# Matmuls without a reader in the prologue of a two-layer attention kernel

## Chip, cores and metric

One core of a Trainium2 chip runs the kernel. The metric is the device time of one execution in microseconds (us), the median over several runs; lower is better.

## What is computed

Two layers, each a self-attention block over an image x of shape 8 x 256 x 32 x 32 (8 images, 256 channels, 1024 positions, 8 heads of 32 channels). The second layer has the same form with its own weights.

```python
xn = _group_norm(x, gamma, beta)                       # 32 groups of 8 channels
qkv = jnp.einsum('bchw,oc->bohw', xn, w_qkv) + b_qkv[None, :, None, None]
qkv = qkv.reshape(b, nh, 3 * hd, s)
q, k, v = (qkv[:, :, :hd], qkv[:, :, hd:2 * hd], qkv[:, :, 2 * hd:])
m = jnp.einsum('bhcs,bhct->bhst', q * scale, k * scale)
m = jax.nn.softmax(m, axis=-1)
a = jnp.einsum('bhst,bhct->bhcs', m, v)
out = jnp.einsum('bchw,oc->bohw', a.reshape(b, c, h, w), w_proj) + b_proj[None, :, None, None]
return x + out
```

## The kernel before

The work is cut into 32 slots: 2 layers x 8 images x 2 groups of four heads. A slot has 64 units; a unit is one 128 x 512 tile of scores for one head, computed twice on TensorE. Once by `scores_for_max` (line 424) into one of three PSUM banks `ps_m`, where VectorE reduces it to row maxima (`max_unit`, line 728), and once by `scores_t` (line 397), transposed and with the negated maximum as an added row, into one of three banks `ps_t`, from which ScalarE takes the exponential (line 646). The max computation runs 40 units ahead of the other (`AHEAD`). Scores are single-pass matmuls of 512 columns; to keep their precision q and k are split into a high part (ScalarE, line 665) and a low part (VectorE, `qk_low`, line 746), which DMAs stack into 96 rows of `qs` and `ks`. The other matmuls have plain float32 operands: each appears in the trace as two weight loads and two matmul records. GpSimd adds up tiles of exponentials for the softmax sums (line 897).

All order is written out by hand. Each engine runs its own list, and semaphores join them. The part that matters here is the prologue, ahead of the first slot. TensorE's list there:

- wait for the constant matrix `group` (`loaded`), then `group_stats(0, ps_v)` (line 496), a matmul of four columns that averages statistics over channel groups. It waits for VectorE (`mv_summed`). Behind it ScalarE (`gm`), GpSimd (seven small steps) and ScalarE (line 678) turn the statistics into the normalised image `xn`.
- wait for the weights and `xn`, then four q and k projections of two matmuls each (`project_qk`, line 473, 16 records), `group_stats(1, ps_v)`, and four v projections (`project_v`, line 481, 32 records).
- the first 40 max units, numbered w = 0 to 39. Unit w may start when VectorE has finished unit w - 3 (`max_bank_free`). Behind units 6, 14, 22 and 30 (`w % MAX_GROUP == START_QK`) stands one projection of the second slot, two matmuls and four records into `ps_d`.

VectorE's list in that last part is 40 reductions, a small reduction `neg_max` behind every eighth (line 737), and `qk_low` behind units 10, 18, 26 and 34. Then the slots begin, in which `scores_t` and `scores_for_max` alternate, and from unit 11 on pairs of `weighted_values` (line 445) stand between them.

Of the kernel before, what the change touches and what calls it, by code (L numbers as in the profile page):

```python
# [36 lines left out]
P = 128  # L37
CT = C // P
HG = HEADS // CT
NT = S // P  # L40
HALF = 512
# [4 lines left out]
KROWS = 3 * HD  # L46
# [8 lines left out]
MAX_GROUP = HG * NH  # L55
# [10 lines left out]
START_QK, START_LOW = 6, 2  # L66
# [11 lines left out]
def pooled_in(half):  # L78

    return POOLED if half < END else POOLED_END[half - END]  # L80
# [38 lines left out]
def max_unit_at(n, u):  # L119

    w = AHEAD + u
    return (n, w) if w < UNITS else (n + 1, w - UNITS)
# [26 lines left out]
def dense_at(u, later=0):  # L149

    v = u - later - DENSE_AT[0]
    step, part = divmod(v, 2 * HG)
    if part not in (0, DENSE_AT[1] - DENSE_AT[0]):
        return None, None
    return step, int(part > 0)

def attention_layers(nc, x, w_qkv, w_proj, pars, bias_v, bias_proj, group_in, out):
    nc.disable_value_cache = True  # L160
    ctx = ExitStack()
    with ctx:
        def sb(name, shape, dt=F32):
            return ctx.enter_context(nc.sbuf_tensor(name, shape, dt))

        def bank(name):
            return ctx.enter_context(nc.psum_tensor(name, [P, HALF], F32))
# [12 lines left out]
        group = sb("group", [P, P])  # L180
# [17 lines left out]
        qs = [sb(f"qs{b}", [P, HG, S], F32R) for b in range(2)]  # L198
        ks = [sb(f"ks{b}", [P, HG, S], F32R) for b in range(2)]
# [11 lines left out]
        ps_t = [bank(f"ps_t{b}") for b in range(RING)]  # L211
# [175 lines left out]
        def _(pe):  # L387
# [13 lines left out]
            def max_bank_free(place):  # L401

                if place >= RING:
                    kind, number = MAX_RING[place - RING]
                    if kind == "max":

                        pe.wait_ge(max_done, number + 1)
                    else:

                        pe.wait_ge(norm_done, number + 1)  # L410

            def scores_for_max(slot_n, slot_qk, u):

                n, w = max_unit_at(slot_n, u)
                b = slot_qk if w >= AHEAD else 1 - slot_qk
                hf, h, t, kf = w // (NT * HG), w // MAX_GROUP % HG, w // NH % (NT // NH), w % NH
                if w % MAX_GROUP == 0 and hf == 0:

                    pe.wait_ge(staged[h], 16 * STAGE_DMAS * (n + 1))

                place = MAX_PLACE["max", UNITS * n + w]
                max_bank_free(place)
                c = hf * HALF + t * P
                pe.matmul(ps_m[place % RING][:, :], qs[b][0:KROWS, h, c:c + P],  # L424
                          ks[b][0:KROWS, h, kf * HALF:(kf + 1) * HALF],
                          start=True, stop=True).then_inc(sm_ready, 1)
# [22 lines left out]
            def sums(half, tiles, first=True, last=True):  # L449

                place = MAX_PLACE["sums", half]
                if first:
                    max_bank_free(place)
                for k, t in enumerate(tiles):
                    if t == POOLED_TILES:

                        pe.wait_ge(pool_added, added(half, pooled_in(half) - 1))
                    else:

                        pe.wait_ge(exp_done, HG * (NT * half + t + 1))
                    tile = acc[half % NH] if t < 0 else tile_of(half, t)
                    for h in range(HG):
                        mm = pe.matmul(ps_m[place % RING][HD * h:HD * (h + 1), :], ones[:, :], tile[:, h, :],  # L464
                                       start=first and k == 0, stop=last and k == len(tiles) - 1)
                if last:
                    mm.then_inc(sum_ready, 1)

            def project_qk(g, parity, r, kt, bank=ps_d):

                which, hf = r // NH, r % NH
                c = which * C + g * P
                mm = pe.matmul(bank[:, :], wq[:, kt, c:c + P], xn[parity][:, kt, hf * HALF:(hf + 1) * HALF],  # L473
                               start=(kt == 0), stop=(kt == CT - 1))
                if kt == CT - 1:
                    mm.then_inc(qk_ready, 1)
# [16 lines left out]
            def group_stats(j, bank):  # L493

                pe.wait_ge(mv_summed, j + 1)
                mm = pe.matmul(bank[:, 0:2 * CT], group[:, :], channel_mv[:, :, :], start=True, stop=True)
                mm.then_inc(gm_ready, 1)

            def dense(s, u, first, has_next, has_second):
# [30 lines left out]
                elif has_second:  # L530
# [16 lines left out]
                    project_qk(s.g, 1 - s.v, r, part)  # L547
                elif not has_next and LAST_OUT <= step < LAST_OUT + CT:
                    piece = step - LAST_OUT
                    if part == 0:  # L550
# [5 lines left out]
            def slot(s, first=False, has_next=True, has_second=True, has_third=True):  # L556
                prev = None if first else Slot(s.n - 1, s.j - (1 - s.g), (s.phase + 3) % 4)
                for u in range(UNITS):
# [5 lines left out]
                    for half in range(max(0, NH * s.n - 1), NH * s.n + 1):  # L564
                        if summed_at(half) == (s.n, u):
                            sums(half, (*range(pooled_in(half), NT), POOLED_TILES))
                    if not has_next and u == LAST_SUMS_AT:
                        sums(HALVES - 1, (*range(POOLED_END[-1], NT - 2), POOLED_TILES), last=False)
# [17 lines left out]
                        project_out(CT + 1, 0, last_bank)  # L586

            pe.wait_ge(loaded, 16)
            group_stats(0, ps_v)  # L590

            pe.wait_ge(weights, 32)
            pe.wait_ge(wproj_loaded, 16)
# [12 lines left out]
            pe.wait_ge(v_done, 4)  # L606
            for w in range(AHEAD):
                scores_for_max(-1, 1, w - AHEAD + UNITS)
                if w % MAX_GROUP == START_QK and w // MAX_GROUP < 4:
                    r = w // MAX_GROUP  # L610
                    if r:

                        pe.wait_ge(qkl_done, 4 + r)
                    for kt in range(CT):
                        project_qk(1, 0, r, kt)
# [103 lines left out]
        def _(dve):  # L719
# [31 lines left out]
            def v_out(j, parity, r, bank=ps_d):  # L751

                dve.wait_ge(v_ready, 4 * j + r + 1)
                dve.tensor_tensor(v[parity][:, 2 * r:2 * r + 2, :], bank[:, :].rearrange("p (t c) -> p t c", t=2),
                                  bv[:, :].rearrange("p (t c) -> p t c", t=2), ALU.add).then_inc(v_done, 1)
# [33 lines left out]
            def project_out(j, piece, bank=ps_d):  # L789
                hf, ct = piece // CT, piece % CT  # L790
                if piece == 0:

                    dve.wait_ge(res_loaded, 48 * (j + 1))

                dve.wait_ge(proj_ready, 4 * j + piece + 1)
                r = res[:, NH * ct + hf, :]
                dve.scalar_tensor_tensor(out=r, in0=bank[:, :], scalar=bp[:, ct:ct + 1], in1=r,  # L797
                                         op0=ALU.add, op1=ALU.add).then_inc(proj_done, 1)

            def slot(s, first=False, has_next=True, has_second=True, has_third=True):  # L800
                for u in range(UNITS):
                    step, part = dense_at(u, LATER)
                    if part == 1 and 0 <= step < 4:
                        if s.g == 0 and not first:
                            project_out(s.j - 1, step)
                        if s.g == 1 and has_second:
                            v_out(s.j + 1, 1 - s.v, step)
                    if part == 1 and not has_next and LAST_OUT <= step < LAST_OUT + CT:
                        project_out(s.j, step - LAST_OUT)
                    step, part = dense_at(u, 2 * LATER)  # L810
# [113 lines left out]
MV_STEPS = 4  # L924
GN_STEPS = 7
LAST_OUT = 5
LAST_SUMS_AT = 59
LAST_KT0_AT = 60
STATS_BEFORE = 6
# [43 lines left out]
```

## Time and profile before

| | |
|---|---|
| median of 3 runs | 2108.15 us (2107.35 to 2112.71) |
| profiled execution | 2116.79 us, of which the span is 2115.0 us |
| TensorE busy | 2080.4 us, 98% |
| GpSimd busy | 1781.6 us, 84% |
| VectorE busy | 1699.9 us, 80% |
| ScalarE busy | 1248.6 us, 59% |
| mean granted TensorE clock | 0.993 |

### The profile page before, as it was taken

How to read it: one execution, taken by the hardware profiler on the slowest of the kernel's cores; microseconds unless marked ns; L12 is line 12 of the kernel's file. 1: busy time of each engine (PE TensorE's matmuls, PEld its weight loads, DVE VectorE, ACT ScalarE, POOL GpSimd, SP SyncE). 2: the span in 40 equal slices, each digit the busy share in tenths (PEclk: the TensorE clock that was granted, in tenths of full speed). 3: DMA queues.
4: the chain of work that ended last, by engine and by line, in shares of the span. 5: the costliest groups of instructions: out<-in, count | busy, mean ns of one | idle time of the engine just before them, and what ended most of it. 6: DMA issues, size and time to landing. Idle time of an engine off the chain costs nothing.

```text
span 2115.0 us, 31151 instructions
## 1 busy us (share of the span) xinstructions
PE 2080.4 (98%) x10568; PEld 1148.4 (54%) x10568; DVE 1699.9 (80%) x2896; ACT 1248.6 (59%) x2321; POOL 1781.6 (84%) x565
## 2 busy tenths in 40 slices
PE   6999999999999999999999999999999999999998
PEld 3455555555555555555555555555555555556543
DVE  4788888888888888888888888888887888888882
ACT  1456656565565665656556566565656656566554
POOL 2598888898888988988988888988889889889885
PEclk9899999999999999999999999999999999999999
DMA  4332233422234332244422334232343322433211
GB/s 125 61 88 48 59 88 81 100 56 68 59 81 101 76 77 52 58 100 101 100 40 62 86 81 100 58 73 58 75 100 81 80 50 52 100 81 81 49 32 40
DMA packets 208525, 156.40 MB, mean 74 GB/s; under 512 B 166512, under 2 KB 166640, under 8 KB 208368
## 3 DMA queue, kind: packets, MB, share of 16 engines
q1 hardware_dynamic: 207792, 152.84, 31.9%
q10 hardware_dynamic: 576, 1.57, 0.3%
q8 instruction: 85, 1.39, 0.3%
q14 instruction: 72, 0.59, 0.1%
HBM read 36.32 MB, written 16.78 MB: 25 GB/s over the span
## 4 chain that ended last, share of the span: by engine, by line
PE 93%; DVE 3%; SPq 1%; ACT 1%; issue 1%; DMA 1%; POOL 0%; ACTq 0%; DVEq 0%; POOLq 0%
PE ps_t L397 24%; PE ps_v L445 21%; PE ps_m L424 21%; PE ps_d L473 11%; PE ps_m L464 6%; PE ps_d L488 5%; PE ps_d L481 5%; DVE raw_max L728 2%; ACT pt L646 1%; SPq L304 1%; SPq L294 1%; PE ps_m L473 0%; PE ps_m L481 0%; DMA qs<-neg_max 0%; DMA par<-pars_dram 0%
## 5 line engine op out<-in xcount | busy, mean ns | idle before, releaser
L646 ACT ACTIVATE pt<-ps_t 128x512 f32<-128x512 f32 x2048 | 1122.0, 598 | 804.0 <-PE ps_t L397 796.1
L728 DVE TENSOR_REDUCE raw_max<-ps_m 128x1 f32<-128x512 f32 x2048 | 1338.1, 686 | 301.2 <-PE ps_m L424 299.0
L897 POOL TENSOR_TENSOR acc<-acc,pt 128x2048 f32<-128x2048 f32 x315 | 1441.7, 4577 | 42.9 <-ACT pt L646 1.0
L424 PE MATMUL ps_m<-ks,qs 96*128 96x512 f32 x2048 | 990.1, 484 | 7.4 <-DVE raw_max L728 5.0
L397 PE MATMUL ps_t<-qs,ks 97*128 97x512 f32 x2048 | 843.2, 413 | 1.9 <-ACT pt L646 1.1
L397 PEld LDWEIGHTS ps_t<-qs,ks 97*128 97x128 f32 x2048 | 390.1, 191 | 371.3 <-issue 224.6
L897 POOL TENSOR_TENSOR acc<-pt 128x2048 f32<-128x2048 f32 x64 | 293.0, 4579 | 238.6 <-ACT pt L646 238.6
L445 PE MATMUL ps_v<-pt,v 128*32 128x512 f32 x4096 | 492.4, 598 | 0.0
L424 PEld LDWEIGHTS ps_m<-ks,qs 96*128 96x128 f32 x2048 | 390.5, 191 | 178.6 <-DVE raw_max L728 100.9
L473 PE MATMUL ps_d<-xn,wq 128*128 128x512 f32 x500 | 263.4, 610 | 10.0 <-ACT xn L678 5.7
L445 PEld LDWEIGHTS ps_v<-pt,v 128*32 128x32 f32 x4096 | 113.6, 109 | 259.2 <-issue 183.3
L488 PE MATMUL ps_d<-att,wp 128*128 128x512 f32 x252 | 129.1, 592 | 2.0 <-DVE att L786 2.0
L481 PE MATMUL ps_d<-wq,xn 128*128 128x256 f32 x488 | 125.2, 378 | 0.0
L473 PEld LDWEIGHTS ps_d<-xn,wq 128*128 128x128 f32 x500 | 96.2, 195 | 40.3 <-issue 10.4
L481 PEld LDWEIGHTS ps_d<-wq,xn 128*128 128x128 f32 x488 | 92.3, 189 | 17.1
L775 DVE STREAM_TRANSPOSE turned<-ps_m 128x512 f32<-128x512 f32 x64 | 45.9, 717 | 40.6 <-PE ps_m L464 38.9
L464 PE MATMUL ps_m<-pt,ones 128*32 128x512 f32 x552 | 73.8, 611 | 0.2
L464 PE MATMUL ps_m<-acc,ones 128*32 128x512 f32 x512 | 66.6, 592 | 0.0
L746 DVE SCALAR_TENSOR_TENSOR stage_ql<-ps_d,par,stage_qh 128x512 fp32r<-128x512 f32 x63 | 47.3, 751 | 13.3 <-ACT stage_qh L665 13.3
L665 ACT ACTIVATE stage_qh<-ps_d,par 128x512 fp32r<-128x512 f32 x63 | 43.0, 682 | 23.5 <-DMA ks<-stage_kh 13.7
L488 PEld LDWEIGHTS ps_d<-att,wp 128*128 128x128 f32 x252 | 47.9, 191 | 14.0 <-DVE att L786 2.7
L797 DVE SCALAR_TENSOR_TENSOR res<-ps_d,bp,res 128x512 f32<-128x512 f32 x63 | 46.8, 742 | 9.2 <-PE ps_d L488 9.2
(52 smaller groups left out, 537.5 us busy)
## 6 DMA issues: line engine op xcount, KB each, us to landing
qs<-stage_qh SPq DMA_DIRECT2D x256, 128.0 KB, 2.4
ks<-stage_kh SPq DMA_DIRECT2D x248, 128.0 KB, 2.4
qs<-stage_ql SPq DMA_DIRECT2D x128, 128.0 KB, 2.5
qs<-neg_max SPq DMA_DIRECT2D x1024, 0.5 KB, 2.0
ks<-stage_kl SPq DMA_DIRECT2D x124, 128.0 KB, 2.4
xn<-x_dram SPq DMA_DIRECT2D x16, 512.0 KB, 4.6
res<-x_dram SPq DMA_DIRECT2D x16, 512.0 KB, 4.5
between<-res SPq DMA_DIRECT2D x32, 256.0 KB, 2.3
```

Of the source, the lines that this page charges most:

```text
L397: pe.matmul(ps_t[(UNITS * s.n + u) % RING][:, :], ks[s.qk][0:KROWS + 1, h, t * P:(t + 1) * P], qs[s.qk][0:KROWS + 1, h, hf * HALF:(hf + 1) ...
L424: pe.matmul(ps_m[place % RING][:, :], qs[b][0:KROWS, h, c:c + P], ks[b][0:KROWS, h, kf * HALF:(kf + 1) * HALF], start=True, stop=True).the ...
L445: mm = pe.matmul(ps_v[HD * h:HD * (h + 1), :], v[s.v][:, t, c:c + HD], tile_of(half, t)[:, h, :], start=(t == 0), stop=(t == NT - 1))
L464: mm = pe.matmul(ps_m[place % RING][HD * h:HD * (h + 1), :], ones[:, :], tile[:, h, :], start=first and k == 0, stop=last and k == len(til ...
L473: mm = pe.matmul(bank[:, :], wq[:, kt, c:c + P], xn[parity][:, kt, hf * HALF:(hf + 1) * HALF], start=(kt == 0), stop=(kt == CT - 1))
L481: mm = pe.matmul(bank[:, t * C:(t + 1) * C], xn[parity][:, kt, (2 * r + t) * P:(2 * r + t + 1) * P], wq[:, kt, 2 * C:3 * C], start=(kt == ...
L488: mm = pe.matmul(bank[:, :], wp[:, kt, ct * P:(ct + 1) * P], att[:, kt, hf * HALF:(hf + 1) * HALF], start=(kt == 0), stop=(kt == CT - 1))
L646: act.activation(tile_of(half, t)[:, h, :], ps_t[(UNITS * s.n + u) % RING][:, :], ACT.Exp, scale=SCALE).then_inc(exp_done, 1)
L728: dve.tensor_reduce(raw_max[:, e % 2, t, kf:kf + 1], ps_m[MAX_PLACE["max", UNITS * n + w] % RING][:, :], AX.X, ALU.max)\
L746: dve.scalar_tensor_tensor(out=lo[:, cols], in0=bank[:, :], scalar=par[:, parity, 4 + 2 * which + g:5 + 2 * which + g], in1=hi[:, cols].bi ...
L797: dve.scalar_tensor_tensor(out=r, in0=bank[:, :], scalar=bp[:, ct:ct + 1], in1=r, op0=ALU.add, op1=ALU.add).then_inc(proj_done, 1)
L897: pool.tensor_tensor(acc[hf][:, :, :], a[:, :, :], tile_of(half, t)[:, :, :], ALU.add).then_inc(pool_added, 1)
```

## The change

TensorE's list in the prologue gets matmuls whose results nobody reads. `keep_busy(n)` issues n float32 matmuls of 128 columns, `group` times `group`, into `ps_t[0]`: five between the wait for `group` and `group_stats(0)`, and 18 right behind it. Of the first 40 max units, each but those with `w % 8 == 6` is followed by a second score matmul of 96 rows and 512 columns into `ps_t[0]`, 35 in all. None of them waits on or signals a semaphore of its own. `ps_t[0]` is first used by `scores_t` of the first slot. Nothing is removed and nothing else is moved.

```diff
+            def keep_busy(count):
+
+                for _ in range(count):
+                    pe.matmul(ps_t[0][:, 0:P], group[:, :], group[:, :], start=True, stop=True)
+
             pe.wait_ge(loaded, 16)
+            keep_busy(BUSY[0])
             group_stats(0, ps_v)
+            keep_busy(BUSY[1])
 
             pe.wait_ge(weights, 32)
             pe.wait_ge(wproj_loaded, 16)
...
             for w in range(AHEAD):
                 scores_for_max(-1, 1, w - AHEAD + UNITS)
+                if w % MAX_GROUP != START_QK:
+                    c = w % NT * P
+                    pe.matmul(ps_t[0][:, :], qs[0][0:KROWS, 0, c:c + P], ks[0][0:KROWS, 0, 0:HALF],
+                              start=True, stop=True)
                 if w % MAX_GROUP == START_QK and w // MAX_GROUP < 4:
...
 LAST_OUT = 5
+BUSY = 5, 18
```

## Rows read from the trace of the kernel before

**Rows 1.** The page: span, TensorE's busy time, and the chain by engine.

```profile
span 2115.0 us, 31151 instructions
...
PE 2080.4 (98%) x10568; PEld 1148.4 (54%) x10568; DVE 1699.9 (80%) x2896; ACT 1248.6 (59%) x2321; POOL 1781.6 (84%) x565
...
PE 93%; DVE 3%; SPq 1%; ACT 1%; issue 1%; DMA 1%; POOL 0%; ACTq 0%; DVEq 0%; POOLq 0%
```

**Rows 2.** Timeline of the start: start us, us, engine line op, [idle before, releaser].

```profile
9.78 0.56 PE L496 MATMUL ps_v<-channel_mv,group 128*128 128x4 f32 x2 [9.78 <-DVE channel_mv L767]
...
16.09 3.75 PE L473 MATMUL ps_d<-xn,wq 128*128 128x512 f32 x4 [5.74 <-ACT xn L678]
...
21.34 0.33 PEld L473 LDWEIGHTS ps_m<-xn,wq 128*128 128x128 f32 x1 [0.52 <-issue]
...
22.04 0.19 PEld L473 LDWEIGHTS ps_m<-xn,wq 128*128 128x128 f32 x1 [0.36 <-issue]
```

**Rows 3.** Chain of work, start to first score: start us, us, what.

```profile
9.78 0.58 PE ps_v L496 x2
...
16.09 3.75 PE ps_d L473 x4
19.84 6.22 PE ps_m L473 x12
26.06 0.12 PE ps_v L496 x2
26.18 1.83 PE ps_d L481 x8
28.01 5.19 PE ps_m L481 x24
33.23 0.70 DVE v L754
```

**Rows 4.** DMA issues up to 35 us: landing of the constant matrix.

```profile
group<-group_dram SPq DMA_DIRECT2D x1, 64.0 KB, 4.6
```

**Rows 5.** Timeline: the issue of that DMA, and the two small matmuls at full clock.

```profile
2.11 0.43 SPq L315 DMA_DIRECT2D group<-group_dram x1
...
25.90 0.28 PE L496 MATMUL ps_v<-channel_mv,group 128*128 128x4 f32 x2
```

**Rows 6.** TensorE by stretches, 40 to 76 us: stretch, length, busy, granted clock, DMA.

```profile
41.00:42.00 1.00, 0.82 (x2) 1.00 0.08 1
42.00:43.00 1.00, 0.90 (x2) 0.67 0.11 1
...
49.00:50.00 1.00, 0.78 (x3) 0.91 0.00 0
...
51.00:52.00 1.00, 0.45 (x1) 1.00 0.10 1
...
53.00:54.00 1.00, 1.00 (x2) 0.50 0.00 0
...
75.00:76.00 1.00, 1.00 (x4) 0.50 0.40 70
```

**Rows 7.** Chain of work, 37 to 79 us, with the four projections among the scores.

```profile
37.56 1.72 PE ps_d L473 x4
...
40.27 0.16 DVE neg_max L737
40.43 1.79 DVE raw_max L728 x3
42.23 0.66 DVE stage_ql L746
...
44.33 3.41 PE ps_d L473 x4
...
52.71 3.41 PE ps_d L473 x4
...
61.19 3.41 PE ps_d L473 x4
...
65.79 0.17 DVE neg_max L737
```

**Rows 8.** Timeline, VectorE's reductions behind each of the four projections, with their idle time.

```profile
39.55 0.69 DVE L728 TENSOR_REDUCE raw_max<-ps_m 128x1 f32<-128x512 f32 x1 [0.76 <-PE ps_m L424]
...
48.21 0.69 DVE L728 TENSOR_REDUCE raw_max<-ps_m 128x1 f32<-128x512 f32 x1 [2.93 <-PE ps_m L424]
...
56.39 0.69 DVE L728 TENSOR_REDUCE raw_max<-ps_m 128x1 f32<-128x512 f32 x1 [2.44 <-PE ps_m L424]
...
65.06 0.69 DVE L728 TENSOR_REDUCE raw_max<-ps_m 128x1 f32<-128x512 f32 x1 [2.93 <-PE ps_m L424]
...
66.29 1.89 DVE L728 TENSOR_REDUCE raw_max<-ps_m 128x1 f32<-128x512 f32 x3 [0.34 <-DVE neg_max L737]
...
68.75 3.07 DVE L728 TENSOR_REDUCE raw_max<-ps_m 128x1 f32<-128x512 f32 x5
...
71.86 0.16 DVE L737 TENSOR_REDUCE neg_max<-raw_max 128x4 fp32r<-128x8 f32 x1
```

**Rows 9.** Timeline, the first slot's matmul pairs, at the lower and the full clock.

```profile
73.24 0.63 PE L397 MATMUL ps_t<-qs,ks 97*128 97x512 f32 x1
...
73.67 0.63 PE L424 MATMUL ps_m<-ks,qs 96*128 96x512 f32 x1
...
77.05 0.40 PE L397 MATMUL ps_t<-qs,ks 97*128 97x512 f32 x1
...
77.29 0.40 PE L424 MATMUL ps_m<-ks,qs 96*128 96x512 f32 x1
...
79.36 1.92 PE L445 MATMUL ps_v<-pt,v 128*32 128x512 f32 x16
```

**Rows 10.** Stretches of several us: PE, PEld, DVE, ACT, POOL busy, granted clock, DMA.

```profile
49.00:52.50 3.50, 2.32 (x6) 1.08 (x6) 3.50 (x7) 0.17 (x1) 0.00 (x0) 0.98 0.09 1
...
76.50:80.00 3.50, 3.42 (x19) 1.96 (x22) 3.41 (x8) 3.07 (x6) 2.24 (x1) 1.00 0.82 179
80.00:100.00 20.00, 19.80 (x108) 9.51 (x100) 15.81 (x29) 12.35 (x24) 19.43 (x5) 1.00 0.58 120
```

**Rows 11.** Stretches near the end, same columns.

```profile
2066.00:2073.00 7.00, 6.70 (x30) 2.58 (x28) 1.93 (x4) 5.51 (x12) 6.71 (x3) 1.00 0.39 130
2073.00:2076.60 3.60, 3.60 (x18) 0.88 (x17) 0.00 (x0) 1.68 (x4) 2.53 (x1) 0.54 0.00 0
```

## The prediction

> **What bounds the kernel now.** I read the page first. TensorE is busy 98% of the span and carries 93% of the chain [rows 1]. From 80 us on it hardly idles: 19.80 of 20 us [rows 10]. So time saved ahead of that point stays saved, as everything behind it is one TensorE-bound stream that starts earlier. The edit touches only what lies ahead.
>
> The third is TensorE by stretches. The clock falls to 0.50 at about 42.3, is back by 49.2, falls at 52.6, and so on; the last low stretch ends at 76.5 [rows 6, 10]. What TensorE did before each fall is the same: one score matmul per reduction of VectorE and a pause of 0.2 to 0.4 us, as rows with 0.45 to 0.82 busy show. It rose while projections and the matmuls behind them followed each other without a pause.
>
> The fourth is the chain from 37 to 79 us. In this part the reductions, 0.62 us apart, set the pace (3 in 1.79 to 1.89, 5 in 3.07) [rows 7, 8]. The four records of a projection take 1.72 us at 2.4 GHz and 3.41 at 1.2 GHz [rows 7]. Three banks cover about 1.9 us of it. What they don't cover is VectorE's idle time: 0.76 us behind the first, 2.93, 2.44 and 2.93 behind the others [rows 8].
>
> **The change, part by part.** I make the sum against the profiled execution (span 2115.0, total 2116.79, so 1.8 us lie around the span) and carry its share over to the median of 2108.15, which is 0.4% below it.
>
> *Five small matmuls.* `group` lands at 2.11 + 4.6 = 6.7 us [rows 4, 5]. A 128-column float32 matmul is two records of 128 x 2 columns: 0.107 us each at 2.4 GHz, 0.213 at 1.2. That the weight load of 128 columns fits under it I take from the two 4-column records, which end 0.28 us after the first start although each has such a load [rows 5]. So five take 5 x 0.427 = 2.1 us and end at 8.8, ahead of `group_stats(0)` at 9.78. Cost nothing; if the DMA landed 1 us later, the excess would be on the path.
>
> *Eighteen small matmuls.* They start at 10.36. TensorE idled there until 16.09, while GpSimd and ScalarE prepared `xn` [rows 2, 3]. Queued behind them are the projections. The delay from the start of unbroken work to the rise was 5.77 us at the start; behind the other long idle or thin stretches the rows bound it by about 3.4 (52.6 to 56.0) and 6.2. Taking 5.1 us, the clock rises at 15.5. By then 12 of 18 are done at 0.427, and 6 x 0.213 = 1.3 us remain: end at 16.8, which is 0.7 us after the projections could have begun. These then run at 2.4 GHz: 16.8 + 0.1 + 6.83 = 23.8 instead of 26.06. Gain 2.3 us. Bounds: rise at 13.8, end before 16.09, gain 3.1; or no hiding of the weight loads, 0.427 us at full clock and 0.85 at half, so 6 done at 15.5, 12 x 0.427 behind, projections from 20.6 to 27.5, a loss of 1.4. I take the first since the loads under the v projections' records are hidden wholly (8 in 1.83 us, 24 in 5.19) [rows 3]. The v projections, the staging DMAs (released by the same projections) and the first scores move along by the same 2.3 us.
>
> *Thirty-five second score matmuls.* They have no wait, and nobody waits for them but TensorE's own next instruction. At 2.4 GHz a score matmul costs 0.234 us in the stream (77.05 to 77.29) [rows 9]. A unit is then 0.47 us of TensorE against 0.62 of VectorE: hidden, with 0.15 us to spare. Behind a projection TensorE catches up on three units in 1.4 us instead of 0.7; VectorE needs 1.9 for them, so this is hidden too. What they may buy is the clock. If it stays at 2.4 GHz, each later projection stalls VectorE 0.76 us and not 2.93, 2.44 and 2.93: 2.17 + 1.68 + 2.17 = 6.0 us. The wait of 0.34 us at 66.29 [rows 8] goes too: 6.3.
>
> *The start of the slots.* From 70.7 to 76.5 pairs of score matmuls ran at 0.43 us each, 0.85 per unit [rows 9]. At full clock VectorE sets 0.62. Before, 7.50 us pass from `neg_max` at 71.86 [rows 8] to the first `weighted_values` at 79.36 [rows 9]. After, nine reductions at 0.62, two small ones at 0.16 and one matmul of 0.25 give 6.15. Gain 1.3 us, between 0 and 1.9.
>
> Sum: 2.3 + 6.3 + 1.3 = 9.9 us, or 0.47%. 2108.15 x (1 - 9.9 / 2115) = 2098.3.
>
> **Does the clock stay up?** This decides two thirds of the gain, and no row shows the added load exactly. Two rows bracket it. It fell behind 49.0 to 52.5, six records in 3.5 us, 2.32 us busy. It stayed in 76.5 to 80, where pairs and `weighted_values` kept TensorE busy for 3.42 [rows 10]. It fell once more near the end at 2073, behind a stretch busy for 6.70 of 7 us, in which one score matmul per exponential (about 0.52 us) followed denser work [rows 11]. The change gives two per 0.62 us, above that one and below the second. It is nearer to what stayed, but not by much, above all around `qk_low` (0.66 us) and `neg_max`, where no unit is released for a while.
>
> In TensorE: Matmul & The Clock Gate of the Trainium skill, the closing table of why this matters ties a drop of the clock to idle gaps of about three microseconds between bursts of matmuls. By that rule the score units would never have lost the clock, their second matmuls would bring nothing, and the sum would be the start's 2.3 us alone. The trace disagrees: the clock fell at 42.3 with no pause above 0.8 us [rows 6, 8]. The same page, under back-to-back issue gap, has streams of weight load and 128-column matmul at about 1.45 times the matmul's own time; an estimate by it makes the 18 end near 17.4 and costs 0.6 us of the sum.
>
> **Rivals.**
>
> *A, the clock falls all the same in some thin stretches.* For it: the row at 2066 to 2073. A pair then costs 0.85 us against VectorE's 0.62, and TensorE becomes the bound until the clock is back. A group of eight units with a projection takes 15 x 0.427 + 3.41 = 9.8 us all at half clock and 6.4 all at full; half and half is 8.1. Now the three groups between `neg_max` at 40.27 and at 65.79 take 25.5 us, 8.5 each [rows 7]: 1.2 us less in the three, 0.5 more in the last eight units. With the start: 2.3 + 1.2 - 0.5 = 3.0 us, time 2105.
>
> *B, the small matmuls take their weight loads in the open.* Loss of 1.4 at the start, the rest as forecast: 7.6 - 1.4 = 6.2 us, time 2102.
>
> *C, slower.* TensorE at 1.2 GHz through the score units, the second matmuls on the path. It decides from the point where a pair costs more than the reduction, 0.85 against 0.62. Each of three groups then takes 9.8 in place of 8.5 on average, and the last eight units 6.8 in place of 5.7: 5.0 us. If the small matmuls also don't bring the clock up, they end at 10.36 + 7.7 = 18.05, the rise comes 5.77 later, and the projections end at 18.05 + 6.83 + 2.9 + 0.1 = 27.9, 1.8 us late. Together 6.8 us, time 2115. Against it: TensorE would then be busy without a pause, and behind such work the clock rose in every case of the trace.
>
> *D, no effect.* The gains are absorbed by a wait on another engine or a DMA at the slots' start. TensorE at 98% speaks against it. Time 2108.
>
> **How the numbers follow.** Forecast 0.58, A 0.25, B 0.08, C 0.06, D 0.03. The likeliest gives 2098. At the end of the kernel the clock fell too [rows 11], at moments that will shift; with the bounds of the start and the slots' start this is about 3 us either way, so 2095 on the low side. On the high side the range takes in B and A, to 2107. A measurement of this kernel can tell about 0.3%, 6.3 us, from no change. The forecast lies beyond it, B half, A mostly within, C mostly slower: faster 0.67, within 0.27, slower 0.06.
>
> **What would show it.** Projections of the first slot with weight loads of 0.19 us from the first on and ending near 23.8. No clock below 1.00 from 42 to 77 us. VectorE idle for 0.8 us behind each of the four projections. First `weighted_values` near 69.5. Wrong if a stretch between 30 and 70 us has a granted clock of 0.50, if the 18 small matmuls end beyond 18 us, or if waits on other engines in the first slot take the gain back.

## The result and the profile after

The change takes the median of 14 executions from 2112.54 us before (2107.35 to 2113.43) to 2105.34 us of as many (2103.06 to 2108.22). The ratio is 0.9973, 95% interval 0.9965 to 0.9982. The medians are 7.2 us apart and the means, 2110.65 and 2105.23 us, 5.4 us; they differ because the times of before fall in two groups (below). I had forecast 9.9 us.

The two profiled executions differ by much more: 2116.79 us before, 2105.98 us after, 10.8 us. The page of the changed kernel, beside [rows 1]:

```profile
span 2104.2 us, 31312 instructions
...
PE 2081.7 (99%) x10649; PEld 1155.9 (55%) x10649; DVE 1699.4 (81%) x2896; ACT 1248.7 (59%) x2321; POOL 1780.6 (85%) x565
...
PE 95%; DVE 3%; ACT 1%; issue 0%; DMA 0%; ACTq 0%; SPq 0%; POOL 0%; DVEq 0%; POOLq 0%
```

The timeline of TensorE at the start, after (L592 is `keep_busy`, L618 the second score matmul); it answers to [rows 2, 5]:

```profile
6.72 2.50 PE L592 MATMUL ps_t<-group 128*128 128x128 f32 x10 [6.72 <-DMA group<-group_dram]
9.57 0.59 PE L496 MATMUL ps_v<-channel_mv,group 128*128 128x4 f32 x2 [0.34 <-DVE channel_mv L778]
10.02 6.47 PE L592 MATMUL ps_t<-group 128*128 128x128 f32 x36
16.32 1.88 PE L473 MATMUL ps_d<-xn,wq 128*128 128x512 f32 x4
...
31.80 0.47 PE L424 MATMUL ps_m<-ks,qs 96*128 96x512 f32 x1 [1.32 <-DMA ks<-stage_kh]
```

The chain of work of the same stretch, beside [rows 3]:

```profile
10.16 6.33 PE ps_t L592 x36
16.49 1.72 PE ps_d L473 x4
18.20 5.17 PE ps_m L473 x12
23.37 0.02 issue
...
26.70 4.97 DMA ks<-stage_kh
```

The projections run with TensorE at full clock and end at 23.37 instead of 26.06. The last row is a new wait: v is done at 31.2, but the first score matmul starts at 31.80, released by a staging DMA. Before, it started at 33.98, so the start is worth 2.2 us between these two profiles.

VectorE's reductions behind the four projections, timeline, beside [rows 8]:

```profile
37.34 0.69 DVE L739 TENSOR_REDUCE raw_max<-ps_m 128x1 f32<-128x512 f32 x1 [0.75 <-PE ps_m L424]
...
43.81 0.69 DVE L739 TENSOR_REDUCE raw_max<-ps_m 128x1 f32<-128x512 f32 x1 [0.75 <-PE ps_m L424]
...
50.31 0.69 DVE L739 TENSOR_REDUCE raw_max<-ps_m 128x1 f32<-128x512 f32 x1 [0.76 <-PE ps_m L424]
...
56.80 0.69 DVE L739 TENSOR_REDUCE raw_max<-ps_m 128x1 f32<-128x512 f32 x1 [0.75 <-PE ps_m L424]
...
58.02 1.89 DVE L739 TENSOR_REDUCE raw_max<-ps_m 128x1 f32<-128x512 f32 x3 [0.33 <-DVE neg_max L748]
```

And the stretches after (length, PE, PEld, DVE, ACT and POOL busy, granted clock, DMA), beside [rows 6, 10]:

```profile
30.00:42.00 12.00, 10.16 (x36) 5.85 (x35) 9.60 (x17) 1.39 (x2) 3.64 (x2) 1.00 0.60 127
42.00:54.00 12.00, 11.27 (x37) 6.04 (x35) 10.43 (x19) 2.78 (x4) 0.00 (x0) 1.00 0.05 0
54.00:66.00 12.00, 10.62 (x35) 5.81 (x35) 10.85 (x20) 4.36 (x8) 0.00 (x0) 1.00 0.05 1
```

No stretch is below 1.00, and the idle time behind each projection is 0.75 or 0.76 us. The wait of 0.34 us ahead of three reductions [rows 8] is still there, 0.33 us at 58.02; I had counted it as gained. The first `weighted_values` starts at 69.83, where the prediction had 69.5, against 79.36 before [rows 9]. These 9.5 us are 2.2 at the start, 6.0 between the reductions behind the first and the fourth projection (25.5 us before, 19.5 after), and 1.3 behind them. But for those 0.3 us the mechanism worked in the profile as forecast. What had to be explained is why the timed executions gained only about half of it.

### The profile page after: what moved, and what is told of

The parts are those of the page before. It is cut to its first block, busy times and chain, and to the rows that moved or that the text cites. A ratio compares the mean times of both kernels' runs of the same rounds, so it can differ in the third digit from the quotient of the medians.

```text
span 2104.2 us, 31312 instructions
## 1 busy us (share of the span) xinstructions
PE 2081.7 (99%) x10649; PEld 1155.9 (55%) x10649; DVE 1699.4 (81%) x2896; ACT 1248.7 (59%) x2321; POOL 1780.6 (85%) x565
## 4 chain that ended last, share of the span: by engine, by line
PE 95%; DVE 3%; ACT 1%; issue 0%; DMA 0%; ACTq 0%; SPq 0%; POOL 0%; DVEq 0%; POOLq 0%
PE ps_t L397 24%; PE ps_v L445 22%; PE ps_m L424 22%; PE ps_d L473 10%; PE ps_m L464 6%; PE ps_d L488 5%; PE ps_d L481 5%; DVE raw_max L739 2%; ACT pt L657 1%; PE ps_t L592 0%; PE ps_m L473 0%; DMA ks<-stage_kh 0%; DMA par<-pars_dram 0%; DVE ps_m L792 0%; DVE turned L786 0%
## 5 line engine op out<-in xcount | busy, mean ns | idle before, releaser
L473 PE MATMUL ps_d<-xn,wq 128*128 128x512 f32 x500 | 256.3, 595 | 4.2 <-ACT gm L682 4.2
```

## The experiments

The timed executions of before are not one cloud. In the comparison with the first four runs below, 13 of 35 lie between 2106.8 and 2108.9 us, with mean granted clocks of 0.997 to 0.998, and 22 between 2111.5 and 2113.9, at 0.993 to 0.995. Nothing lies between. I call them the short and the long kind. Theory 1: what the clock costs in the prologue differs between executions, and the profile I worked from shows one of the long kind. Rival 2: profiling lengthens it and the prologue is the same each time.

**Before, again.** The kernel before, unchanged, three times: once timed and profiled, twice profiled only.

> The kernel before, unchanged, for the spread of its executions and a second profile. Theory 1 (the profiled execution of before was a long one: how many stretches at 1.2 GHz the prologue meets differs from execution to execution): levels near 2107.6 and 2112.6 us again, the longer with the lower mean granted clock; a profile near 2108 has fewer or shorter low stretches from 42 to 77 us than the 23.9 us of the first one. Rival 2 (profiling lengthens this kernel, the prologue is the same each time): the profile is near 2117 again with the same low stretches, and timed runs have one clock value.

> The kernel before once more, one look with a profile, to see an execution of the short level (about 2107 us, mean clock 0.998), if it comes up; about a third of the executions so far are there. Theory 1: such an execution has at most some 8 us at 1.2 GHz in all, so most of the falls of the score units are missing, and the first weighted_values starts at 72 to 75 us in place of 79.4. Rival: its prologue is as in the first profile and the difference lies elsewhere.

> As the run ahead of it: a further look at the kernel before. Whatever level it falls in, time minus 1.8 us minus the prologue's part should be the same, up to what the end and one DMA wait in the middle vary (some 3 us).

The timed run has a median of 2112.90 us over 11 executions, 2 of them short and 9 long, and a ratio of 1.0004 (0.9994 to 1.0014) to the same kernel beside it. How many of a dozen executions are short is thus itself loose: 2 of 11 here, 13 of 35 beside it. The profiles took 2113.17, 2112.46 and 2107.30 us. The first two are of the long kind, the third of the short. Stretches of the first (2113.17 us), same columns as above:

```profile
30.00:42.00 12.00, 9.89 (x25) 4.64 (x23) 7.89 (x14) 1.39 (x2) 4.69 (x2) 0.86 0.66 147
42.00:54.00 12.00, 10.13 (x17) 4.37 (x17) 9.03 (x16) 1.39 (x2) 0.00 (x0) 0.67 0.05 0
54.00:66.00 12.00, 10.44 (x19) 4.70 (x17) 6.56 (x12) 2.74 (x4) 0.00 (x0) 0.64 0.03 2
66.00:78.00 12.00, 10.55 (x26) 7.09 (x27) 10.87 (x18) 5.08 (x10) 0.12 (x1) 0.69 0.23 40
```

Stretches of the third (2107.30 us):

```profile
30.00:42.00 12.00, 9.56 (x29) 4.78 (x27) 9.12 (x16) 1.39 (x2) 5.34 (x2) 1.00 0.73 157
42.00:54.00 12.00, 9.20 (x23) 4.18 (x23) 10.43 (x19) 2.78 (x4) 0.00 (x0) 1.00 0.05 2
54.00:60.00 6.00, 4.09 (x12) 1.85 (x11) 4.87 (x10) 1.39 (x2) 0.00 (x0) 1.00 0.04 2
60.80:67.60 6.80, 6.34 (x14) 4.19 (x14) 6.44 (x12) 2.39 (x4) 0.00 (x0) 0.50 0.06 0
```

The same program, without a second score matmul, keeps the full clock through all four projections and loses it once ahead of 78 us, at 60.8. VectorE's idle time behind the later projections, in the timeline of the third:

```profile
45.00 0.69 DVE L728 TENSOR_REDUCE raw_max<-ps_m 128x1 f32<-128x512 f32 x1 [0.76 <-PE ps_m L424]
...
51.49 0.69 DVE L728 TENSOR_REDUCE raw_max<-ps_m 128x1 f32<-128x512 f32 x1 [0.75 <-PE ps_m L424]
...
57.99 0.69 DVE L728 TENSOR_REDUCE raw_max<-ps_m 128x1 f32<-128x512 f32 x1 [0.75 <-PE ps_m L424]
```

The first `weighted_values`, timeline of TensorE, of the third execution:

```profile
71.74 1.50 PE L445 MATMUL ps_v<-pt,v 128*32 128x512 f32 x12
```

and of the first:

```profile
79.47 1.92 PE L445 MATMUL ps_v<-pt,v 128*32 128x512 f32 x16
```

7.7 us apart at this point, and 5.9 at the end, since the third met a low stretch at 2071 us and the first none there. The third started `weighted_values` a little ahead of the 72 to 75 us that I had expected, and had some 10 us at the lower clock in all, not 8. Theory 1 holds and the rival falls: profiling does not make the long kind, since it showed both. Up to this point the change gains 1.9 us on the third profile and 9.6 on the first. The 1.9 are 1.2 at the start (the reduction behind the first projection at 38.51 against 37.34) and 0.7 in the start of the slots, where the low stretch lies. The timed executions have the same split: the mean of the change is 2.6 us below that of the six short ones beside it and 7.5 below that of the eight long ones.

The profile that the prediction rests on, 2116.79 us, is longer than every timed execution of before (at most 2114.06). Its start is that of the other long ones, 79.36 against 79.47. What it has beyond the 2113.17 us of the first profile here is in the main the lower clock at its end, from 2073 us on [rows 11], where this one shows none.

**One half of the change alone.**

```diff
-            keep_busy(BUSY[0])
-            keep_busy(BUSY[1])
```

> Only the 35 second score matmuls; the small ones are left out. My working: 7.6 us (ratio 0.9964). Theory 1 says about 3 to 4 us on average (ratio 0.998), since typical executions of before lose less in the score units than the profiled one. No clock below 1.00 between the first projections and 70 us.

Measured: median 2105.97, mean 2106.51, lowest 2105.17 us; ratio 0.9983 (0.9974 to 0.9992). The mean is 4.2 us below that of before on the same chip. No execution is of the long kind: all 11 are below 2108.4, and the profile has a clock of 1.00 in every stretch from 22 to 78 us. The second score matmuls carry most of the mean gain, less than my 7.6, as theory 1 had it. The lowest time stays 1.6 to 2.1 us above the lowest ones of the change, 2103.59 and 2103.06, which I put down to the start. In its profile the start costs less: the projections end at 24.45 us without any small matmul, and the first `weighted_values` starts at 70.60, 0.8 us behind the change.

```diff
-                if w % MAX_GROUP != START_QK:
-                    c = w % NT * P
-                    pe.matmul(ps_t[0][:, :], qs[0][0:KROWS, 0, c:c + P], ks[0][0:KROWS, 0, 0:HALF],
-                              start=True, stop=True)
```

> Only the 5 and 18 small matmuls; the second score matmuls are left out. By my working 2.3 us faster than before at any place of the clock's fall (ratio 0.9989), with the low stretches of the score units still there. Rival (the small ones bring nothing on average because they end after xn is ready and the first scores then wait for staging DMAs): ratio 1.000.

> Only 5 and 14 small matmuls, no second score matmuls. The start alone with 18 showed no gain on average (ratio 1.0002). If the gain of about 2 us is there at each level and the mean was spoilt by how many of its executions fell in the long level, the lowest time is 2104.5 to 2105.5, the bulk of the long level near 2110, and the ratio 0.998 to 1.000. If the start brings nothing without the second score matmuls, the levels are those of the kernel before, 2107 and 2111.5 to 2114.

With 18 small ones: lowest 2105.57, seven of 12 executions between 2108.3 and 2110.8, mean 2110.81; ratio 1.0002 (0.9993 to 1.0012). With 14: lowest 2105.08, most at 2108.9 to 2110.6, mean 2109.45; ratio 0.9991 (0.9981 to 1.0000). The lowest time and the bulk of the long executions each lie some 1.3 to 3 us below those of before, so the gain of the start is there. But only 4 of these 23 executions have a mean clock of 0.996 or more, against 20 of the 53 of before beside them. The start alone may make the long kind more frequent, but the unchanged kernel had only 2 of 11 in the run above, so the share isn't settled. In the two profiles the first `weighted_values` starts at 74.89 us with 18 (2110.31 us) and at 77.75 with 14 (2114.28 us). With 14 the clock falls already at 33, right behind the start of the scores; the wait ahead of the first score is 0.78 us as before, and why it falls there stays open.

**How much work holds the clock.**

```diff
-                    pe.matmul(ps_t[0][:, :], qs[0][0:KROWS, 0, c:c + P], ks[0][0:KROWS, 0, 0:HALF],
+                    pe.matmul(ps_t[0][:, 0:P], qs[0][0:KROWS, 0, c:c + P], ks[0][0:KROWS, 0, 0:P],
                               start=True, stop=True)
```

> The change with second score matmuls of 128 columns in place of 512. If it is the amount of TensorE work that holds the clock, it falls again between 35 and 75 us and the ratio is near that of the start alone (0.998 to 0.9995). If short pauses are what lets it fall and any matmul fills them, it stays up and the ratio is that of the change, 0.9973.

Measured: mean 2107.56 us, ratio 0.9988 (0.9978 to 0.9997), one execution of 12 at 2112.08. That is between the change and the start alone. Stretches of its profile:

```profile
50.00:60.00 10.00, 8.03 (x30) 4.33 (x28) 8.86 (x17) 2.19 (x4) 0.00 (x0) 1.00 0.06 1
...
63.00:69.00 6.00, 6.00 (x16) 4.66 (x15) 5.35 (x9) 4.03 (x8) 0.38 (x1) 0.50 0.40 78
```

There are as many matmuls as in the change, and the clock fell all the same, once, about 62, where the slots start. So a matmul of 128 columns in each pause wasn't enough in this profile, while one of 512 was in each of the seven profiles that have it. The mean clocks of the timed executions go the same way: 0.996 to 0.998 in 11 of the 12 here, 0.997 to 1.000 with the change.

**Are the second matmuls hidden?**

```diff
-                    pe.matmul(ps_t[0][:, :], qs[0][0:KROWS, 0, c:c + P], ks[0][0:KROWS, 0, 0:HALF],
-                              start=True, stop=True)
+                    for _ in range(2):
+                        pe.matmul(ps_t[0][:, :], qs[0][0:KROWS, 0, c:c + P], ks[0][0:KROWS, 0, 0:HALF],
+                                  start=True, stop=True)
```

> The change with two extra score matmuls per unit in place of one. My working: 3 x 0.234 = 0.70 us of TensorE per unit against 0.62 of VectorE, so TensorE becomes the bound: (0.70 - 0.62) x 35, about 2.9 us slower than the change in the first 40 units, clock at 1.00 throughout. If TensorE's matmuls in this stretch are hidden by more than I think, no difference.

Chain of work of its profile:

```profile
43.06 1.72 PE ps_d L473 x4
...
49.80 1.72 PE ps_d L473 x4
...
56.53 1.72 PE ps_d L473 x4
```

Groups are 6.74 us apart; in the change 6.49 (the projections in its chain stand at 41.83, 48.32 and 54.81). A unit took 0.68 us of TensorE and the chain goes through `ps_t L619`, the extra matmuls, where it went through VectorE. The first exponential starts at 64.76, 1.9 us later than in the change, and the lowest time is 1.2 us above it. The mean, 2106.10, and the ratio, 0.9974 (0.9965 to 0.9982), can't be told from those of the change, so the 1.9 us stand on the profile. The direction is as expected and the size smaller; the last units stay with VectorE and a unit costs 0.68, not 0.70. One second matmul is hidden, two are not.

**Fewer small matmuls.**

```diff
-BUSY = 5, 18
+BUSY = 5, 14
```

> The change with 14 in place of 18 small matmuls. In the profile of the change the 18 end at 16.3 us, 0.55 us after xn is ready. If only their end matters, 14 give up to 0.6 us more than the change (median near 2104.7) and the first projection starts at about 15.9. If the clock then rises later in some executions because work is thinner, the median is level with or above the change.

Median 2103.96, mean 2104.53 us over 7 executions (2103.52 to 2105.64), ratio 0.9973 (0.9961 to 0.9984). In its profile the first projection starts at 15.95 us, the first score matmul at 30.96 in place of 31.80, released by v and no longer by a DMA, and the first exponential 0.8 us earlier than in the change. The three later profiles with 14 have their first score matmul at 31.04 to 31.11. The lowest time is no better, so in the times this is level or a little better, not more.

**The change again, beside two further versions.** In both, each projection among the scores is split, which addresses the 0.75 us that is left at full clock:

```diff
-                if w % MAX_GROUP == START_QK and w // MAX_GROUP < 4:
-                    r = w // MAX_GROUP
-                    if r:
+                r, place = w // MAX_GROUP, w % MAX_GROUP
+                if r < 4 and place in (5, 7):
+                    if r and place == 5:
                         pe.wait_ge(qkl_done, 4 + r)
-                    for kt in range(CT):
-                        project_qk(1, 0, r, kt)
+                    project_qk(1, 0, r, int(place == 7))
+                else:
+...
```

The second version also moves two DMA issues of ScalarE:

```diff
+            act.wait_ge(qkh_done, 4)
+            for r in (0, 2):
+                act.dma_start(ks[0][HD * r:HD * (r + 1), 0, :].bitcast(F32),
+                              stage["kh"][0:HD, :].bitcast(F32)).then_inc(staged[0], 16)
             act.wait_ge(qkl_done, 4)
             for h in range(HG):
                 for r, part in enumerate(("kh", "kl", "kh")):
+                    if h == 0 and r != 1:
+                        continue
```

> The change as it is, on the same chip as the three runs ahead. Theory 1: median 2104 to 2106 with single executions from 2103 to 2108, mean some 5 to 6 us below the mean of before, and no low clock between the rise and 2050 us in its profile.

> The run with 14 small matmuls, and each projection among the scores split: its first matmul behind unit 5 of a group of eight, its second behind unit 7, both in place of the extra score matmul there. If the 0.75 us that VectorE idles behind each projection even at 2.4 GHz comes from 1.72 us of projection in one piece, halves of 0.86 us hide and 4 x 0.75 = 3.0 us go: median 2101 to 2101.5. If the wait for the low part of the projection before now stalls TensorE at unit 5, half or less of it.

> As the run ahead of it, and ScalarE issues the two DMAs of head 0 that need only the high part of k ahead of its wait for the low part. In the profile of the change the first score matmul waited for the third of these DMAs until 31.67 us, 0.45 us after v was done. Expected: up to 0.45 us less than the run ahead. If the DMAs share the queues' time so that head 0 lands no earlier, the same time.

| on one chip | executions | median us | mean us | ratio to before |
|---|---|---|---|---|
| before | 18 | 2112.19 | 2110.78 | 1 |
| the change | 8 | 2106.01 | 2105.88 | 0.9975 (0.9965 to 0.9985) |
| split, 14 small | 5 | 2101.14 | 2101.06 | 0.9951 (0.9939 to 0.9964) |
| split, 14 small, DMAs first | 5 | 2099.90 | 2100.31 | 0.9948 (0.9935 to 0.9960) |

The mean of the change lies 4.9 us below that of before, and its median at 2106.01, both just outside what I expected. In its profile the clock is 1.00 up to 2099 us.

The timeline of the split version no longer shows the pause of 0.75 us behind a projection; the reductions around the second, third and fourth follow each other without one:

```profile
39.71 3.07 DVE L738 TENSOR_REDUCE raw_max<-ps_m 128x1 f32<-128x512 f32 x5
...
45.36 3.07 DVE L738 TENSOR_REDUCE raw_max<-ps_m 128x1 f32<-128x512 f32 x5
...
51.00 3.07 DVE L738 TENSOR_REDUCE raw_max<-ps_m 128x1 f32<-128x512 f32 x5
```

Its first exponential starts at 59.39 us, 3.4 ahead of the change, of which the four small matmuls fewer make 0.8.

The DMAs first were to bring the first score matmul forward. They don't, as it no longer waits for a DMA with 14 small matmuls. Timeline of the split version, then of the one with the DMAs first:

```profile
31.05 0.50 PE L424 MATMUL ps_m<-ks,qs 96*128 96x512 f32 x1 [0.78 <-DVE v L764]
```

```profile
31.04 0.50 PE L424 MATMUL ps_m<-ks,qs 96*128 96x512 f32 x1 [0.79 <-DVE v L770]
```

What differs comes later. In the split version ScalarE waits for its last staging DMA before it can take the high part of the second slot's first projection, and VectorE waits for that:

```profile
38.32 0.69 ACT L675 ACTIVATE stage_qh<-ps_d,par 128x512 fp32r<-128x512 f32 x1 [14.39 <-DMA ks<-stage_kh]
...
39.04 0.75 DVE L756 SCALAR_TENSOR_TENSOR stage_ql<-ps_d,par,stage_qh 128x512 fp32r<-128x512 f32 x1 [0.44 <-ACT stage_qh L675]
```

With the DMAs first ScalarE starts it at 37.44, VectorE doesn't wait there, and the first `weighted_values` starts at 65.86 in place of 66.41.

The split version is where I expected it. The mean with the DMAs first is 0.75 us lower still, but with five executions each the intervals overlap, and the gain rests on the 0.55 us of the profiles. The last version is 10.5 us below the mean of before, about twice the gain of the change.

**The end of the kernel.** The two profiles of the change have the same prologue: the first exponential starts at 62.82 and 62.87 us. Their spans are 2104.2 and 2101.8. Stretches of the longer:

```profile
2062.70:2066.00 3.30, 3.30 (x17) 0.57 (x16) 0.00 (x0) 0.96 (x2) 1.80 (x1) 0.50 0.00 0
2066.10:2069.40 3.30, 2.52 (x10) 1.04 (x6) 0.00 (x0) 2.60 (x6) 0.00 (x0) 1.00 0.00 0
2069.50:2072.80 3.30, 3.30 (x14) 1.05 (x18) 0.00 (x0) 1.83 (x4) 3.30 (x1) 0.50 0.00 0
```

and of the shorter:

```profile
2062.70:2066.00 3.30, 3.30 (x21) 1.09 (x20) 0.00 (x0) 1.81 (x5) 2.46 (x1) 1.00 0.00 0
...
2069.50:2072.80 3.30, 3.30 (x35) 0.93 (x31) 0.62 (x1) 0.81 (x2) 3.30 (x1) 1.00 0.00 0
```

Ahead of these stretches the shorter execution is the later one, as the same `weighted_values` show, in the longer and then in the shorter:

```profile
2057.16 1.92 PE L445 MATMUL ps_v<-pt,v 128*32 128x512 f32 x16
```

```profile
2057.81 1.92 PE L445 MATMUL ps_v<-pt,v 128*32 128x512 f32 x16
```

So the two stretches at the lower level cost some 3 us, of which 2.4 are left between the spans.

## Why the prediction was right and wrong

**What bounds the kernel, and that time saved early stays saved: right.** 9.5 us were gained at the first `weighted_values` and 10.8 at the end. Part of the other 1.3 is a wait of `scores_t` on a DMA of the maxima, 0.6 us long in before's trace between 1100 and 1200 us, which the change's doesn't have there. I see no link to the edit. The rest wasn't traced.

**The small matmuls: right in size between the two profiles, and a draw like the rest.** I had the 18 end at 16.8 and the projections at 23.8; they ended at 16.49 and 23.37. Their weight loads start 0.213 us apart until the clock rises, at about 14.7, and 0.11 apart from then on, so rival B, weight loads in the open, falls. The estimate of 17.4 us for their end, which I had worked out from the Trainium skill (TensorE: Matmul & The Clock Gate, back-to-back issue gap), was too long as well: it needs 0.155 us per record at full clock. But the rise comes at another moment each time. In the second profile of the change the 18 end at 17.05, and in that of the start alone at 17.36. Without small matmuls the first score matmul starts at 33.98, 33.87, 32.95, 32.53 and 32.32 us in five profiles; with 18 of them, at 31.14, 31.77, 31.80, 31.83 and 32.15 in five. So the term of 2.3 us can be anything from 0.2 to 2.8, and is 1.4 between the means of the five. What I had missed besides is the staging DMA, which kept 0.6 us in the first profile of the change, and that the start alone leaves the rest of the prologue to chance.

**The clock stays up: right in the profiles.** In all seven profiles with second score matmuls of 512 columns the clock is 1.00 from the projections past 80 us, so rivals A and C don't appear there. The stalls of 0.75 us are those of the short profile of before, which has no second matmul: it is the clock that sets them. Of the 22 timed executions of the change none is of the long kind, which rules out C. Five, at 2107.3 to 2108.3 us, have a mean clock of 0.997, lower than the 0.998 of the profile of the change with its two low stretches at the end. None of the five was profiled, so where they lost the clock isn't known and A isn't excluded for them. That A's 2105 us is the measured median is luck. The doubled run shows that C's other half, TensorE as the bound, is one more matmul away even at full clock.

**The step that failed is the first sentence of the sum: to carry the profile's share over to the median.** It took the losses of one execution, stalls of 2.93, 2.44 and 2.93 us and pairs at half clock, for those of the kernel. Of the terms of 6.3 and 1.3 us, 6.0 and 1.3 hold against that profile; the 0.3 are the wait that stayed. Against the short kind they come to 0.7 us, with 1.2 from the start 1.9 in all. With 13 of 35 executions of the short kind, 0.37 x 1.9 + 0.63 x 9.6 gives 6.8 us; 5.4 and 4.9 were measured. The rest may lie in the low stretches at the end, which cost the first profile of the change some 3 us and two of the three later profiles of before nothing; how often each kernel meets them was not measured. The three times that I had were 2112.71, 2107.35 and 2108.15, with the profile at 2116.79. This spread of 0.25 to 0.45%, as large as the gain that I forecast, should have told me. I took it for noise, when the clock made it, and the clock was the subject of the change.

In TensorE: Matmul & The Clock Gate, the Trainium skill says in its part on what is actually happening that the monitor behind the clock gate doesn't start anew with a kernel, so the moment of a change differs from run to run. The trace agrees that the moment differs: with the projections starting at 16.09, 15.90 and 16.06 us they end at 26.06, 24.41 and 25.04 in three profiles of the same program. That this is the reason, no run here shows. Whoever takes that rule seriously treats a profile's low stretches as one draw.

**The range and the chances.** 2095 to 2107 was laid around 2108.15, the median of three executions, two of which were short. The median of 14 lies 4.4 us above it. That 2105.34 us falls in the range says little for the working, as the upper part had been laid there for A and B. For faster by more than 0.3% I had put 0.67. The measured 0.27% (0.18 to 0.35) is clear of no change, but not beyond that bound.

## What to carry to other kernels

When the clock changes in a stretch that an edit touches, one profile shows one draw of it: look at several executions, their times and their mean clocks, before pricing a stall that the clock made, and price the edit against each kind. A stretch in which TensorE waits for another engine once per unit can be kept at full clock by unread matmuls, as long as the unit's total on TensorE stays below the other engine's time; here those of 512 columns did it, and those of 128 helped less. And the stall that is left at full clock can be worth as much: splitting the four projections, with four small matmuls fewer, took another 4.8 us off the mean (3.4 in the profiles ahead of the first `weighted_values`) without any further work for TensorE.

## What was unexpected of the hardware

- The same program lost the clock four or five times in its prologue in some executions and once in others, with the first `weighted_values` 7.7 us apart. Its timed executions fall in two separate bands, 2106.8 to 2108.9 and 2111.5 to 2114.1 us.
- A second matmul of 128 columns in each pause did not hold the clock in its one profile (0.50 from 63 to 69 us); one of 512 columns did in seven.
- At the end, two short stretches at 1.2 GHz cost some 3 us in one of two executions of the change that had run alike to within 0.7 us until then.
- In the prologue the clock rose up to 3 us apart in executions of the same program: the four projections end anywhere from 24.41 to 26.06 us.
